# Overflow blocks shared by three tiles, copies that spread the edge fields, and a denser q, k, v stage in a graph layer kernel

## The chip, the cores and the metric

The kernel runs on one core of a Trainium2 chip. The metric is the device time of one execution in microseconds (us). TensorE is called PE, its weight loads PEld, VectorE DVE, ScalarE ACT, GpSimd POOL, and SyncE, which only issues DMAs here, SP. Each engine works through its own instruction stream in order and meets the others at semaphores.

## What is computed

There are 3125 nodes with 256 features and 50000 edges `src`, `dst`, `edge_weight`. A node row is normalised, and three branches use it:

```python
xn = layernorm(x)
gnn = relu(segment_sum(edge_weight[:, None] * xn[dst], src) @ w_gnn)
q, k, v = feature(xn @ wq + bq), feature(xn @ wk + bk), xn @ wv + bv   # feature = elu + 1
mix = (q @ (k.T @ v)) / (q @ sum(k)) @ wo + bo                         # 8 heads of 32
x = x + gnn + mix
x = x + experts(layernorm(x))   # 8 experts 256-512-256 with GELU, top 2 of each token
```

## The kernel before, in words

**Tiles and slots.** The nodes are 25 tiles (`NT`) of 125 rows. Because the segment sum and the product with `w_gnn` commute, the kernel first writes `table = xn @ w_gnn` to DRAM and then sums rows of `table`. For a tile the edges are put into 18 blocks (`C`) of 128 lanes: 17 (`NW`) windows of edges, and one overflow block for what did not fit a window. A sum is one indirect gather of 128 rows of `table` on POOL (L690), and one product on PE with a one-hot matrix of the edge weights (L899, which the hardware runs as two instructions). There are 450 sums. `rows` is a ring of 12 (`RING`) gathered blocks.

**The front**, up to about 239 us, finds the lane of every edge. DVE makes `mask` (which tile an edge belongs to, L1079), waits for the load of `x_in`, takes the moments of tiles 5 to 24 (L1056 to L1063), scans `seen` (L1084), and sums the overflow offsets (`spill_at`, `spill_b`, L1102 and L1103). Then 17 windows follow. In a window w, PE forms prefix counts in two halves (`prefix`, L840 to L846; the second half is the one that ends with L846), DVE turns them into lanes (L1111 to L1120), then writes `hot_lane` (L1126) and the six `fields` (L1135, six instructions), and PE multiplies the two together (`place`, L856 and L859). Between these steps stands the work of a node tile: ACT normalises `x_in` (L732), PE transposes it (`xturn`, L869), ACT copies it to `xn_all` (L742), PE multiplies with `w_gnn` (`gee`, L879), ACT copies to `g_out` (L748), and SP stores it. The order of all of it is that of the numbers in `front()`: each step has a position, and each engine walks the sorted list and takes the steps that are its own. SP, after the last tile, fills the DRAM tensor `extra` with zeros (L579) and waits for that. The front ends with `slots_set`.

**The main plan** (`stages()`) is a sorted list in the same manner; its unit is one sum. q, k, v of tile t stand at position 3 + 3t (`QKV_STEP`), so until position `QKV_END` = 81 each tile comes with three sums. After that come attention, `x2`, routing and experts, pair by pair of tiles. The first three pairs (`WAIT_PAIRS`) end later than their sums: they store their rows to the DRAM tensor `base` and read them back (`basein`); later pairs keep them in `x_keep`. On POOL the gathers share the stream with the `send` of a pair (four indirect stores, L699) and the `give` of an expert block (L709).

Of the kernel before, what the change touches and what calls it, by code (L numbers as in the profile page):

```python
# [22 lines left out]
P = 128  # L23
# [10 lines left out]
SPILL = 8  # L34
LN_SPLIT = 5
WAIT_PAIRS = 3
# [3 lines left out]
NB = NT * C  # L40
HEADS, HD = 8, 32
# [7 lines left out]
RING = 12  # L49
# [44 lines left out]

def update_of(k):

    return next(p for p in range(PAIRS) if k < full_slots(p))


def front():  # L100
# [15 lines left out]
QKV_AT, QKV_STEP = 3, 3  # L116
# [99 lines left out]
def build(nc, x, src, dst, edge_weight, w_gnn, wq, bq, wk, bk, wv, bv, wo, bo, gamma, beta, Wr, br,  # L216
          W1, b1, W2, b2, out):
    ctx = ExitStack()
    with ctx:
# [36 lines left out]
        slot_col = sb("slot_col", [P, NT, C], I32)  # L256

# [21 lines left out]
        over_w = sb("over_w", [P, J], F32, early)  # L279
# [3 lines left out]
        with ExitStack() as placing:  # L283
# [7 lines left out]
            zeros = sb("zeros", [P, 800], F32, placing)  # L291
            src_i = sb("src_i", [P, J], I32, placing)
            tile_i = sb("tile_i", [P, J], I32, placing)
            tile_f = sb("tile_f", [P, J], F32, placing)
            rest = sb("rest", [P, J], F32, placing)
# [5 lines left out]
            below = sb("below", [P, P], F32, placing)  # L301
# [3 lines left out]
            seen = sb("seen", [P, NT, J], BF16, placing)  # L305
            spilled = sb("spilled", [P, NW, NT], F32, placing)
            spill_at = sb("spill_at", [P, NW, NT], F32, placing)
            spill_b = sb("spill_b", [P, NW, NT], BF16, placing)
# [6 lines left out]
            flag = sb("flag", [P, NW, COLS + SPILL], F32, placing)  # L315
# [11 lines left out]

        rows = sb("rows", [P, RING, D])
        onehot = sb("onehot", [P, 2, PART, T])
# [51 lines left out]
        end_at = sb("end_at", [1, NE], I32)  # L381
# [48 lines left out]
        g_stored = [sem(f"g_stored{i}") for i in range(2)]  # L430
        (mask_set, seen_set, spill_set, counted, prefix_mm, half_ranked, hot_set, field_set, placed, place_taken) = map(sem, (
# [5 lines left out]
        slots_set = sem("slots_set")  # L437
# [121 lines left out]
        def _(sp):  # L559
# [96 lines left out]
        def _(pool):  # L656
# [27 lines left out]
            for name, p, q in plan:  # L684
                if name == "sum":
                    x_ = p
                    if x_ >= RING:
                        pool.wait_ge(block_added, x_ - RING + 1)
                        apart(pool, pool_passed)
                    pool.indirect_dma_start(rows[:, x_ % RING, :], None, table,  # L690
                                            bass.IndirectOffsetOnAxis(ap=slot_col[:, x_ // C, x_ % C:x_ % C + 1], axis=0))\
                        .then_inc(row_in[x_ % RING], 16)
# [22 lines left out]
        def _(act):  # L715
# [20 lines left out]
            for name, i, half in front_plan:  # L736
# [6 lines left out]
                if name == "gee":  # L743
# [4 lines left out]
                    act.activation(g_out[0:T, t % 2, :], g_p[0:T, :], ACT.Copy).then_inc(g_copied, 1)  # L748
                if name == "place":
# [75 lines left out]
        def _(pe):  # L825
# [62 lines left out]
            for name, p, q in plan:  # L888
                n = tiles_of(p) if p < PAIRS else 0
                if name == "sum":  # L890
# [7 lines left out]
                    pe.wait_ge(row_in[x_ % RING], 16 * (x_ // RING + 1))  # L898
                    pe.matmul(agg[t % 2][0:T, :], onehot[:, (i * parts_of(0) + part) % 2, x_ % PER_PAIR % PART, :], rows[:, x_ % RING, :],  # L899
# [128 lines left out]
        def _(dve):  # L1028
# [52 lines left out]
            moments(LN_SPLIT, NT, 1)  # L1081
# [14 lines left out]
            s(dve.tensor_tensor(vals[:, 5, 0:J], rest[:, :], vals[:, 4, 0:J], ALU.subtract))  # L1096
# [3 lines left out]
            s(dve.tensor_scalar(spilled[:, :, :], count_w.rearrange("p (w t) -> p w t", w=NW), -float(P), 0.0, ALU.add, ALU.max))  # L1100
            for w in range(1, NW):
# [306 lines left out]
```

## Time and profile before

| what | value |
|---|---|
| three runs | 1136.21, 1137.12, 1140.66 us; median 1137.12 |
| the profiled execution | 1139.93 us, span 1138.0 us |
| granted clock of PE, mean | 0.837 |
| busy share of the span | PE 75%, PEld 58%, DVE 59%, ACT 21%, POOL 55% |
| first gather | 239.35 us |
| idle time of POOL ahead of the gathers | 386.5 us, of it 236.1 before the first |

The profile shows one execution. Busy time leaves out the time in which an engine issues a DMA or handles semaphores, so an engine can be the bound of a stage at less than full share. The granted clock is a share of 2.4 GHz: 1.00 is 2.4 GHz and 0.50 is 1.2 GHz, and between these a stretch holds both.

### The profile page before, as it was taken

The numbers are of one execution on the slowest core, as the hardware profiler recorded it, in microseconds if no ns is written. First come the engines' busy times: TensorE is split into PE (matmuls) and PEld (weight loads), VectorE is DVE, ScalarE is ACT, GpSimd is POOL, SyncE is SP. The second block draws the span as 40 slices with busy tenths as digits, with TensorE's granted clock in tenths as the row PEclk, the third lists the DMA queues.
The fourth block names the chain that finished last, engine by engine and source line by source line (L and its number), as shares of the span: only waits on it lengthen the run. The fifth ranks groups of instructions, "written<-read, shape, count | busy, mean of one in ns | idle before, by whom it ended". The sixth has DMA issues, their size and how long they took to land.

```text
span 1138.0 us, 14896 instructions
## 1 busy us (share of the span) xinstructions
PE 857.4 (75%) x4316; PEld 658.0 (58%) x4316; DVE 666.4 (59%) x1845; ACT 235.5 (21%) x550; POOL 621.7 (55%) x571
## 2 busy tenths in 40 slices
PE   1227766449998577978887788887978887878995
PEld 1115555439997355856665556565756565656774
DVE  6598999946776586565536455464545455552221
ACT  1003310004543120012212111120201121212442
POOL 0000000047777666767777777777777777741332
PEclk9658987769999767579889879697978889878998
DMA  5201121056556733444445444444444454433232
GB/s 157 71 9 33 33 78 54 1 168 194 136 133 165 268 93 97 110 125 118 128 114 131 111 132 117 125 115 124 105 109 123 117 126 114 121 74 72 47 57 33
DMA packets 81313, 120.56 MB, mean 106 GB/s; under 512 B 16593, under 2 KB 62272, under 8 KB 81236
## 3 DMA queue, kind: packets, MB, share of 16 engines
q0 software_dynamic: 36064, 72.86, 26.6%
q1 hardware_dynamic: 40164, 40.53, 11.9%
q10 hardware_dynamic: 5008, 6.22, 1.8%
q8 instruction: 39, 0.64, 0.2%
q14 instruction: 38, 0.31, 0.1%
HBM read 90.96 MB, written 28.55 MB: 105 GB/s over the span
## 4 chain that ended last, share of the span: by engine, by line
PE 38%; DVE 19%; DMA 18%; issue 12%; POOL 10%; ACT 2%; ACTq 1%; SPq 1%; POOLq 1%; DVEq 0%
PE bank L899 11%; DMA rows<-table,slot_col 7%; POOL rows L690 7%; DMA out<-y,x_blk 5%; DVE fields L1135 4%; PE bank L912 4%; DMA x_in<-in_x 3%; POOL out L709 3%; DVE hot_lane L1126 2%; PE bank L909 2%; DVE seen L1084 2%; PE bank L1000 2%; DMA x<-base 2%; PE bank L1009 1%; PE bank L1021 1%
## 5 line engine op out<-in xcount | busy, mean ns | idle before, releaser
L690 POOL DMA_INDIRECT rows<-table,slot_col x450 | 463.0, 1029 | 386.5 <-DVEq L1173 236.1
L899 PE MATMUL bank<-rows,onehot 128*125 128x256 f32 x900 | 304.2, 447 | 89.1 <-DMA rows<-table,slot_col 88.7
L899 PEld LDWEIGHTS bank<-rows,onehot 128*125 128x125 f32 x900 | 172.4, 217 | 138.8 <-DMA rows<-table,slot_col 97.0
L709 POOL DMA_INDIRECT out<-y,x_blk x56 | 91.7, 1638 | 101.3 <-DMA out<-y,x_blk 55.4
L1383 DVE TENSOR_TENSOR h_l<-bank,h_h 128x512 fp32r<-128x512 f32 x56 | 38.7, 691 | 128.7 <-ACT h_h L816 128.6
L699 POOL DMA_INDIRECT routed<-z,to_row x50 | 64.5, 1290 | 23.0 <-issue 21.5
L1188 DVE TENSOR_TENSOR onehot<-lane_row,slot_row 128x750 f32<-128x750 f32 x75 | 70.3, 937 | 8.4 <-PE bank L899 5.3
L1021 PE MATMUL bank<-w2h,h_h 128*128 x224 | 72.4, 323 | 0.0
L1190 DVE TENSOR_TENSOR onehot<-onehot,slot_w 128x750 f32<-128x750 f32 x75 | 70.6, 941 | 2.6
L1135 DVE TENSOR_TENSOR fields<-mask,vals 128x600 bf16<-128x600 bf16 x102 | 70.8, 763 | 0.0
L856 PE MATMUL bank<-fields,hot_lane 128*128 128x150 bf16 x391 | 43.7, 286 | 33.4 <-issue 33.4
L1380 DVE TENSOR_TENSOR x_l<-bank,x_h 128x256 fp32r<-128x256 f32 x56 | 23.3, 417 | 75.3 <-ACT x_h L806 75.3
L1022 PE MATMUL bank<-w2l,h_h 128*128 x224 | 66.4, 296 | 0.0
L1023 PE MATMUL bank<-w2h,h_l 128*128 x224 | 66.3, 296 | 0.0
L856 PEld LDWEIGHTS bank<-fields,hot_lane 128*128 128x128 bf16 x391 | 40.8, 150 | 35.9 <-issue 35.6
L811 ACT ACTIVATE h<-bank 128x512 f32<-128x512 f32 x56 | 33.4, 597 | 131.2 <-PE bank L1002 131.2
L821 ACT ACTIVATE y<-bank,x_blk 128x256 f32<-128x256 f32 x56 | 26.5, 474 | 152.2 <-PE bank L1023 152.2
L1000 PE MATMUL bank<-w1h,x_h 128*128 x112 | 56.0, 500 | 0.0
L879 PE MATMUL bank<-wg_s,xn_all 128*125 128x256 f32 x100 | 35.1, 484 | 20.2 <-ACT xn_all L742 20.2
L1021 PEld LDWEIGHTS bank<-w2h,h_h 128*128 128x128 f32 x224 | 45.4, 202 | 7.6 <-issue 0.9
L1001 PE MATMUL bank<-w1l,x_h 128*128 x112 | 49.4, 441 | 0.0
L1002 PE MATMUL bank<-w1h,x_l 128*128 x112 | 49.3, 441 | 0.0
(243 smaller groups left out, 1512.9 us busy)
## 6 DMA issues: line engine op xcount, KB each, us to landing
x_blk<-routed SPq DMA_DIRECT2D x56, 129.0 KB, 2.8
rows<-table,slot_col POOLq DMA_INDIRECT x450, 3.0
w2l<-in_L_ffn_W SPq DMA_DIRECT2D x8, 512.0 KB, 10.7
w1l<-in_L_ffn_W ACTq DMA_DIRECT2D x8, 512.0 KB
table<-g_out SPq DMA_DIRECT2D x25, 125.0 KB
extra<-zeros SPq DMA_DIRECT2D x8, 390.6 KB
x_keep<-in_x SPq DMA_DIRECT2D x25, 125.0 KB
extra_in<-extra SPq DMA_DIRECT2D x25, 125.0 KB
```

The costliest lines, as they stand in the source:

```text
L690: pool.indirect_dma_start(rows[:, x_ % RING, :], None, table, bass.IndirectOffsetOnAxis(ap=slot_col[:, x_ // C, x_ % C:x_ % C + 1], axis=0))\
L699: pool.indirect_dma_start(routed, bass.IndirectOffsetOnAxis(ap=to_row[0:T, p % 2, b, k:k + 1], axis=0), z[0:T, p % 2, b, k, :], None).then ...
L709: pool.indirect_dma_start(out, bass.IndirectOffsetOnAxis(ap=x_blk[:, k % XBUF, D + 1:ROW].bitcast(I32), axis=0), y[:, k % YBUF, :], None, ...
L856: pe.matmul(place_p[w % 2].rearrange("p (f t) -> p f t", f=FIELDS), hot_lane[:, w % 2, :, j], fields[:, w % 2, :, j // 2, :, j % 2], start ...
L899: pe.matmul(agg[t % 2][0:T, :], onehot[:, (i * parts_of(0) + part) % 2, x_ % PER_PAIR % PART, :], rows[:, x_ % RING, :], start=c == 0, sto ...
L1000: pe.matmul(h_p, x_h[:, k % 2, c, :], high, start=False, stop=False)
L1021: pe.matmul(y_p, h_h[:, c, :], high, start=False, stop=False)
L1022: pe.matmul(y_p, h_h[:, c, :], low, start=False, stop=False)
L1023: m = pe.matmul(y_p, h_l[:, c, :], high, start=False, stop=c == HC - 1)
L1135: m = dve.tensor_tensor(fields[:, w % 2, f, :, :, :], mask[:, :, lo:lo + n].rearrange("p t (a u) -> p a t u", u=2), vals[:, f, lo:lo + n]. ...
L1188: s(dve.tensor_tensor(now, iota_row[:, :].unsqueeze(1).to_broadcast([P, hi - lo, T]), row_of.unsqueeze(2).to_broadcast([P, hi - lo, T]), A ...
L1190: dve.tensor_tensor(now, now, w_of.unsqueeze(2).to_broadcast([P, hi - lo, T]), ALU.mult).then_inc(onehot_set, 1)
```

## The change

Six things change together.

1. *Shared overflow blocks.* The overflow offsets run on over groups of three tiles (`SHARE` = 3), so that one gathered block `spill_rows` serves the overflow of three tiles. The gathers of the overflow block of 16 tiles fall away (434 instead of 450); the 450 products on PE stay. `spill_col` is the sum of three tiles' columns.
2. *Spread copies.* ACT copies a window of `mask`, and of each of the six `vals`, into `mask_pair` and `vals_pair` (seven copies of 128x600, step `spread`), and DVE multiplies the two in one instruction of 128x3600 instead of six of 128x600. Both tensors have one buffer: a spread waits for the `fields` of the window before it, and `fields` waits for its spread.
3. *Order of the front.* The moments of tiles 5 to 24 come after `spill_b` instead of before the scan, and the node tiles stand at other positions: tiles 5 to 24 from position 8 on, every 6.4.
4. *q, k, v every second sum* (`QKV_STEP` = 2), which puts `QKV_END` at 56.
5. *Two pairs* instead of three go by way of `base`.
6. *Room.* `RING` is 10 instead of 12, `zeros` is 200 wide and is read four times over by each of the eight fills, some tensors share memory, and the DVE part of the split of `bias_rows` stands in window 5.

```diff
-WAIT_PAIRS = 3
+WAIT_PAIRS = 2
-RING = 12
+RING = 10
...
+        at.append((10 * w - 5, 4, "spread", w, 0))
     for t in range(NT):
-        at.append((-30 + 4.5 * t, 5, "xturn", t, 0))
-        at.append((-27 + 4.5 * t, 6, "gee", t, 0))
+        x_ = -40 + 4 * t if t < LN_SPLIT else 8 + 6.4 * (t - LN_SPLIT)
+        at.append((x_, 5, "xturn", t, 0))
+        at.append((x_ + 3, 6, "gee", t, 0))
...
-QKV_AT, QKV_STEP = 3, 3
+QKV_AT, QKV_STEP = 3, 2
...
-                sp.dma_start(extra.rearrange("(p a) n -> p (a n)", p=T)[:, k * w:(k + 1) * w], zeros[0:T, 0:w]).then_inc(zeros_out, 16)
+                sp.dma_start(extra.rearrange("(p a) n -> p (a n)", p=T)[:, k * w:(k + 1) * w].rearrange("p (r n) -> p r n", r=4), zeros[0:T, :].unsqueeze(1).to_broadcast([T, 4, w // 4])).then_inc(zeros_out, 16)
...
+                    elif t % SHARE == 0:
+                        g = t // SHARE
+                        if g >= 2:
+                            pool.wait_ge(block_added, (g - 1) * SHARE * C)
+                            apart(pool, pool_passed)
+                        pool.indirect_dma_start(spill_rows[:, g % 2, :], None, table,
+                                                bass.IndirectOffsetOnAxis(ap=spill_col[:, g:g + 1], axis=0)).then_inc(spill_in[g % 2], 16)
...
+                if name == "spread":
+                    w = i
+                    lo, n = w * COLS, COLS + 1
+                    if not w:
+                        act.wait_ge(vals_set, 1)
+                    if w:
+                        act.wait_ge(field_set, w)
+                    act.activation(mask_pair[:, :, :, :], mask[:, :, lo:lo + n].rearrange("p t (a u) -> p a t u", u=2), ACT.Copy)
+                    for f in range(FIELDS):
+                        m = act.activation(vals_pair[:, f, :, :, :],
+                                           vals[:, f, lo:lo + n].rearrange("p (a u) -> p a u", u=2).unsqueeze(2).to_broadcast([P, n // 2, NT, 2]), ACT.Copy)
+                    m.then_inc(spread_set, 1)
...
-            moments(LN_SPLIT, NT, 1)
...
+            s(dve.tensor_reduce(spill_sum[:, :], spilled[:, :, :].rearrange("p w t -> p t w"), AX.X, ALU.add))
+            n = NT // SHARE * SHARE
+            first, sums = (a.rearrange("p (g i) -> p g i", i=SHARE) for a in (spill_at[:, 0, 0:n], spill_sum[:, 0:n]))
+            for i in range(1, SHARE):
+                s(dve.tensor_tensor(first[:, :, i], first[:, :, i - 1], sums[:, :, i - 1], ALU.add))
...
+            moments(LN_SPLIT, NT, 1)
...
-                    for f in range(FIELDS):
-                        m = dve.tensor_tensor(fields[:, w % 2, f, :, :, :], mask[:, :, lo:lo + n].rearrange("p t (a u) -> p a t u", u=2),
-                                              vals[:, f, lo:lo + n].rearrange("p (a u) -> p a u", u=2).unsqueeze(2).to_broadcast([P, n // 2, NT, 2]),
-                                              ALU.mult)
-                    m.then_inc(field_set, 1)
+                    dve.wait_ge(spread_set, w + 1)
+                    dve.tensor_tensor(fields[:, w % 2, :, :, :, :].rearrange("p f a t u -> p f (a t u)"),
+                                      mask_pair[:, :, :, :].rearrange("p a t u -> p (a t u)").unsqueeze(1).to_broadcast([P, FIELDS, (COLS + 1) * NT]),
+                                      vals_pair[:, :, :, :, :].rearrange("p f a t u -> p f (a t u)"), ALU.mult).then_inc(field_set, 1)
```

ACT before, in the front about window 2: it works on node tiles (`x_in`, `xn_all`, `g_out` are one tile's three steps) and takes the result of a window (`places`) between them.

```order
L752 ACTIVATE places<-bank 128x150 [waits placed]
L732 ACTIVATE x_in<-x_in,rs 125x256 [waits x_ready]
L742 ACTIVATE xn_all<-bank 128x2x125 [waits xn_turned]
L748 ACTIVATE g_out<-bank 125x256 [waits g_stored0,g_mm]
```

The same engine in the change, window 2 from its spread on:

```order
L788 ACTIVATE places<-bank 128x150 [waits placed]
L780 ACTIVATE mask_pair<-mask 128x600 [waits field_set]
L782 ACTIVATE vals_pair<-vals 128x600 x6
L772 ACTIVATE g_out<-bank 125x256 [waits g_stored0,g_mm]
L756 ACTIVATE x_in<-x_in,rs 125x256 [waits x_ready]
L766 ACTIVATE xn_all<-bank 128x2x125 [waits xn_turned]
```

The seven copies now stand ahead of the next tile's `x_in`, and they wait for `field_set`, which DVE gives at the end of `fields` of window 1.

PE before, the prefix counts of window 3: a transposition and a `gee` stand ahead of the second half, as they do in the change.

```order
L840 MATMUL bank<-seen,ones_b 128x275 [waits half_ranked]
L841 MATMUL bank<-mask,below_b 128x275
L879 MATMUL bank<-wg_s,xn_all 125x256 [waits g_copied,xn_t_set]
L879 MATMUL bank<-wg_s,xn_all 125x256
L840 MATMUL bank<-seen,ones_b 128x300 [waits half_ranked]
L841 MATMUL bank<-mask,below_b 128x300
L845 MATMUL bank<-mask,big_b 128x200
L846 MATMUL bank<-spill_b,ident_b 128x200
```

PE in the change, window 2: the transposition L905 stands between the two halves of the prefix counts, and waits for `x_normed` from ACT.

```order
L876 MATMUL bank<-seen,ones_b 128x275 [waits half_ranked]
L877 MATMUL bank<-mask,below_b 128x275
L905 MATMUL bank<-ident,x_in 128x125 [waits xn_t_set,x_normed]
L905 MATMUL bank<-ident,x_in 128x125
L876 MATMUL bank<-seen,ones_b 128x300 [waits half_ranked]
L877 MATMUL bank<-mask,below_b 128x300
L881 MATMUL bank<-mask,big_b 128x200
L882 MATMUL bank<-spill_b,ident_b 128x200
```

In the change every window from 1 to 13 has such a transposition between its spread and its second half; windows 0, 14, 15 and 16 have none. Tile by tile they are 5, 7, 8, 10, 11, 13, 14, 16, 18, 19, 21, 22 and 24.

## Rows read from the trace of the kernel before

**Rows 1.** Windows: busy time (instructions) of each engine by stretch, then PE's granted clock:

```profile
core 0: us, PE busy (x) PEld busy (x) DVE busy (x) ACT busy (x) POOL busy (x), PEclk, DMA share, GB/s
...
85.00:204.00 119.00, 80.05 (x591) 64.31 (x591) 111.17 (x178) 26.11 (x66) 0.00 (x0) 0.84 0.14 47
...
239.00:357.00 118.00, 109.38 (x636) 98.82 (x637) 74.49 (x143) 50.23 (x152) 92.03 (x85) 0.94 0.62 170
357.00:497.00 140.00, 102.20 (x410) 79.91 (x408) 94.51 (x340) 18.84 (x36) 95.92 (x91) 0.70 0.51 152
497.00:1000.00 503.00, 415.91 (x1898) 301.53 (x1897) 257.77 (x824) 85.66 (x179) 391.23 (x356) 0.87 0.46 118
```

**Rows 2.** Timeline of DVE before the windows: start, duration, what, [idle before]:

```profile
23.32 4.37 DVE L1079 TENSOR_SCALAR mask<-tile_b 128x391 bf16<-128x391 bf16 x25
...
42.13 6.63 DVE L1056 BATCH_NORM_STATS2 stat<-x_in 125x6 f32<-125x256 f32 x20 [14.44 <-DMA x_in<-in_x]
...
52.93 21.67 DVE L1084 TENSOR_TENSOR_SCAN seen<-first_not,mask 128x391 bf16<-128x391 bf16 x25
...
82.47 0.39 DVE L1103 TENSOR_SCALAR spill_b<-spill_at 128x425 bf16<-128x425 f32 x1
```

**Rows 3.** Timeline of DVE: `fields` of windows 0, 13 and 16:

```profile
87.37 3.66 DVE L1135 TENSOR_TENSOR fields<-mask,vals 128x600 bf16<-128x600 bf16 x6
...
199.17 4.69 DVE L1135 TENSOR_TENSOR fields<-mask,vals 128x600 bf16<-128x600 bf16 x6
...
224.82 3.63 DVE L1135 TENSOR_TENSOR fields<-mask,vals 128x600 bf16<-128x600 bf16 x6
```

**Rows 4.** Groups of DVE instructions from 85 to 228 us:

```profile
L1135 DVE TENSOR_TENSOR fields<-mask,vals 128x600 bf16<-128x600 bf16 x102 | 70.8, 763 | 0.0
L1126 DVE TENSOR_TENSOR hot_lane<-lane_of,key 128x3968 bf16<-128x3968 bf16 x17 | 39.0, 2293 | 0.6
```

**Rows 5.** Groups of ACT instructions of two sizes, whole span:

```profile
L785 ACT ACTIVATE w1h<-w1l 128x1024 fp32r<-128x1024 f32 x8 | 8.1, 1045 | 7.0 <-DMA w1l<-in_L_ffn_W 7.0
L796 ACT ACTIVATE z<-z 125x512 f32<-125x512 f32 x12 | 7.5, 622 | 0.0
```

**Rows 6.** Timeline of all engines in window 3:

```profile
107.64 0.36 ACT L748 ACTIVATE g_out<-bank 125x256 f32<-125x256 f32 x1
107.91 0.59 ACT L732 ACTIVATE x_in<-x_in,rs 125x256 f32<-125x256 f32 x1
...
108.55 0.43 PE L869 MATMUL bank<-ident,x_in 125*128 125x125 f32 x2 [0.98 <-ACT x_in L732]
...
109.46 1.13 PE L879 MATMUL bank<-wg_s,xn_all 128*125 128x256 f32 x4 [0.20 <-ACT xn_all L742]
...
110.79 0.25 PE L846 MATMUL bank<-spill_b,ident_b 128*128 128x200 bf16 x1
...
111.08 0.47 DVE L1111 TENSOR_REDUCE rank_f<-bank 128x12 f32<-128x300 f32 x1 [1.34 <-PE bank L846]
...
112.59 2.29 DVE L1126 TENSOR_TENSOR hot_lane<-lane_of,key 128x3968 bf16<-128x3968 bf16 x1
```

**Rows 7.** Timeline of PE in window 0, the same `gee` at another clock:

```profile
87.28 2.07 PE L879 MATMUL bank<-wg_s,xn_all 128*125 128x256 f32 x4 [0.47 <-ACT xn_all L742]
```

**Rows 8.** Windows: the stretch of the zero fills:

```profile
154.00:184.00 30.00, 18.50 (x147) 16.16 (x144) 28.55 (x48) 1.18 (x4) 0.00 (x0) 0.72 0.30 112
```

**Rows 9.** Chain that ended last, near its start (start, us, what):

```profile
7.27 34.77 DMA x_in<-in_x
```

**Rows 10.** Timeline of PE in the q, k, v stage:

```profile
302.58 1.03 PE L899 MATMUL bank<-rows,onehot 128*125 128x256 f32 x4
...
303.45 1.05 PE L909 MATMUL bank<-xn_all,w_in 128*128 128x125 f32 x8
```

**Rows 11.** Groups of POOL from 357 to 497 us (idle before them last):

```profile
L690 POOL DMA_INDIRECT rows<-table,slot_col x79 | 83.0, 1051 | 37.7 <-issue 21.1 <-PE bank L899 16.6
```

**Rows 12.** Groups of POOL from 497 to 1000 us:

```profile
L690 POOL DMA_INDIRECT rows<-table,slot_col x288 | 290.4, 1008 | 87.8 <-issue 74.4 <-PE bank L899 13.4
```

**Rows 13.** Timeline of POOL: the longest idle time of the third pair:

```profile
433.20 0.95 POOL L690 DMA_INDIRECT rows<-table,slot_col  x1 [4.07 <-PE bank L899]
```

More of the change, by code:

```diff
@@ L34 @@
 SPILL = 8
+SHARE = 3
 LN_SPLIT = 5
-WAIT_PAIRS = 3
+WAIT_PAIRS = 2
 BIG = 65536.0
@@ L40 @@
 NB = NT * C
+GROUPS = -(-NT // SHARE)
 HEADS, HD = 8, 32
@@ L92, in full_slots, with sum_of @@
     return max(0, -(-(2 * 2 * T * (p + 1) - NE * (P - 1)) // P))
+def sum_of(r):
+    return r // NW * C + r % NW
 def update_of(k):
@@ L256, in build @@
         slot_col = sb("slot_col", [P, NT, C], I32)
+        spill_col = sb("spill_col", [P, GROUPS], I32)
         early = ExitStack()
@@ L294, in build @@
             tile_f = sb("tile_f", [P, J], F32, placing)
+            over_w = tile_f
             rest = sb("rest", [P, J], F32, placing)
@@ L300, in build @@
             big_b = sb("big_b", [P, P], BF16, placing)
-            below = sb("below", [P, P], F32, placing)
+            below = rest[:, 0:P]
             below_b = sb("below_b", [P, P], BF16, placing)
@@ L436, in build @@
             "over_step"))
-        slots_set = sem("slots_set")
+        slots_set, cols_set = sem("slots_set"), sem("cols_set")
+        spill_in = [sem(f"spill_in{i}") for i in range(2)]
         row_in = [sem(f"row_in{c}") for c in range(RING)]
@@ L897, in _ @@
                         pe.wait_ge(onehot_set, i * parts_of(0) + part + 1)
-                    pe.wait_ge(row_in[x_ % RING], 16 * (x_ // RING + 1))
-                    pe.matmul(agg[t % 2][0:T, :], onehot[:, (i * parts_of(0) + part) % 2, x_ % PER_PAIR % PART, :], rows[:, x_ % RING, :],
+                    if c < NW:
+                        r = t * NW + c
+                        pe.wait_ge(row_in[r % RING], 16 * (r // RING + 1))
+                        from_rows = rows[:, r % RING, :]
+                    else:
+                        g = t // SHARE
+                        pe.wait_ge(spill_in[g % 2], 16 * (g // 2 + 1))
+                        from_rows = spill_rows[:, g % 2, :]
+                    pe.matmul(agg[t % 2][0:T, :], onehot[:, (i * parts_of(0) + part) % 2, x_ % PER_PAIR % PART, :], from_rows,
                               start=c == 0, stop=c == C - 1).then_inc(block_added, 1)
@@ L1158, in _ @@
             dve.wait_ge(place_taken, NW + 1)
-            dve.scalar_tensor_tensor(slot_col[:, :, :], by_slot(1), float(P // 2), by_slot(2), ALU.mult, ALU.add)
+            dve.scalar_tensor_tensor(slot_col[:, :, :], by_slot(1), float(P // 2), by_slot(2), ALU.mult, ALU.add).then_inc(cols_set, 1)
             dve.tensor_copy(slot_row[:, :, :], by_slot(0))
+            n = NT // SHARE * SHARE
+            dve.wait_ge(cols_set, 1)
+            with nc.allow_low_precision(reason="row numbers under 3125 with zeros"):
+                dve.tensor_reduce(spill_col[:, 0:n // SHARE], slot_col[:, 0:n, NW].rearrange("p (g i) -> p g i", i=SHARE), AX.X, ALU.add)
+                dve.tensor_reduce(spill_col[:, n // SHARE:], slot_col[:, n:NT, NW].rearrange("p (g i) -> p g i", g=1), AX.X, ALU.add)
             s(dve.tensor_tensor(slot_w[:, :, :], by_slot(3), by_slot(4), ALU.add))
```

36 lines of the change are left out of this document (20 added, 16 removed).

## The prediction, on record before the kernel ran

> **What bounds the kernel now.** I read the busy time by stretch first, then the timeline inside each stretch, and the idle time of POOL last. From 85 to 204 us DVE is busy for 111 of 119 us [rows 1]: the windows are DVE's, and PE waits for it. Before them DVE stands idle for 14.4 us, waiting for the load of `x_in`, with the scan behind that wait [rows 2]. From 239 to 357 us, the q, k, v stage, PE is busy for 109 of 118 us [rows 1]. After that no engine is full, and the reader has to look at POOL. From 497 to 1000 us its 288 gathers take 1.008 us each and the idle time ahead of them is 87.8 us, which is 0.305 us each [rows 12]: POOL never waits, it only pays a fixed gap, and 356 instructions with their gaps fill the stretch (391 us busy [rows 1] and 356 times 0.305 us, 109 us, are 500 of 503). So a gather costs 1.31 us there. From 357 to 497 us the gathers have 37.7 us of idle time for 79, 13.6 us more than the gap [rows 11]: here POOL also stalls.
>
> **The start of the front.** The scan no longer stands behind the load. It can begin when `mask` ends, at 27.7 us, instead of 52.9 [rows 2]: 25.2 us earlier. The moments (42.13 to 52.93, 10.8 us [rows 2]) now stand between `spill_b` and the first window, with the load long done. A reduction of 425 columns and two small additions are new; I take 1.0 us for them (a reduction of 300 columns takes 0.47 [rows 6]). The end of `spill_b`, 82.9 us, becomes 58.7, the moments bring it to 69.5. From there to the end of `fields` of window 0 it was 8.2 us (91.03 less 82.86 [rows 2, 3]); with the shorter `fields` below, 6.5. So window 0 ends at 76.0 instead of 91.0: **minus 15.0 us**.
>
> **A window's own costs.** The one multiplication of 3600 is priced by `hot_lane`, also bf16 in long runs: 2.293 us for 3968 [rows 4], so 2.08 us, against six of 0.59 to 0.78 (3.63 and 4.69 a window [rows 3]). The other end is the old pace, 600 in 0.763 [rows 4], 4.6 us a window. I take 2.08, as the operands have the form of `hot_lane`. A copy of 600 columns on ACT: 622 ns for 512 and 1045 for 1024 [rows 5] give 0.826 ns a column and 695 ns for 600; neighbours overlap by 0.09 (107.64 plus 0.36 against 107.91 [rows 6]), so seven take 4.3 us. The bounds are 3.0 and 5.6.
>
> **The loop that the change closes.** Follow window 2 through the three orders shown. The spread waits for `fields` of window 1. The tile's `x_in` stands behind the spread on ACT. The transposition waits for `x_in`. The second half of the prefix counts stands behind the transposition on PE. Lanes, `hot_lane` and `fields` of window 2 wait for that half on DVE, and the next spread waits for `fields`. Nothing in this ring overlaps; before, the ring did not exist, since `fields` waited for no copy. A turn costs:
> - spread 4.3 us, handing over 0.15;
> - from the end of the spread to the end of the prefix half, 3.1 us where a `gee` stands in it (107.91 to 111.04 [rows 6]), about 2.0 where only the transposition does (0.28 of `g_out`, 0.64 of `x_in`, 0.45, and 0.62 of the half). Over the 13 windows that have it, by the orders, 37 us at the clock of window 3. At 1.2 GHz `gee` takes 2.07 instead of 1.13 [rows 6, 7] and the sum is 53. The granted clock was 0.84 with PE busy for 80 of 119 us [rows 1], and PE will be less busy in a longer window; I take the middle, 45 us, 3.45 a window;
> - from there to the end of `hot_lane` 3.84 us (111.04 to 114.88 [rows 6]), and `fields` 2.08.
>
> That is 13.8 us a window, 180 us for windows 1 to 13. Before, they took 203.86 less 91.03, 112.8 us, 8.7 each [rows 3]: **plus 67 us**. Even with copies that cost nothing the turn is 9.5 us, not below what it replaces.
>
> **Windows 14 to 16** have no tile. DVE's part alone is 2.0 plus 2.29 plus 2.08, 6.4 us, and the ring of spread and `fields` 6.5; three take 19.7 instead of 24.6 (228.45 less 203.86 [rows 3]): **minus 4.9 us**. Two reductions for `spill_col`, about 0.5 us, stand in the tail: **plus 0.5**. `bias_rows` leaves the tail, but PE's last `place` hides it there already: 0.
>
> **The zero fill** starts behind the last tile, now at about 252 us instead of 154, and the gathers would start at 287. Before, 3.2 MB took the 30 us from 154 to 184, at 112 GB/s with the stores beside them [rows 8]; at that rate it ends at 282, in time. The pieces are 800 bytes now, not 3200. The slow end is the load of `x_in`, 2.56 MB in 34.8 us [rows 9], by which the fill takes 43.5 and ends at 296. SP would be 9 us late, and DVE would feel about 4 of it through the stores of q. I take 0, bounds 0 and 9. The Trainium skill, page "DMA: Bandwidth & Descriptors", Specifications, puts the smallest transfer at line rate at 512 bytes; by it the pieces cost nothing and the sum keeps its 0, by the load's row the sum gains 4. No row of before has 800-byte pieces alone.
>
> **The q, k, v stage.** PE bounds it. Two sums' four products take 0.87 us (302.58 to 303.45 [rows 10]), so one less per tile saves 0.435 us, 25 times: **minus 10.9 us**.
>
> **The stage behind it** pays for that. At its start POOL had issued 85 gathers [rows 1] for 78 sums; now 53 sums are done, and the ring of 10 lets it be at about position 64. Up to position 162, where 497 us stood, it issued 77; now 98, less the overflow gathers of tiles 4, 5, 7 and 8, so 94. Seventeen more at 1.05 plus 0.30 us [rows 11]: **plus 23 us**. The stall of 13.6 us loses the 3.8 us that the third pair's read of `base` cost (4.07 less the gap [rows 13]). With two buffers fewer, each of the other stalls may grow by up to 2.7 us; I take 3 for all: **minus 1**. If all of the added gathers fell into stalls the stage would gain, at most 13.6; bounds plus 10 and plus 32.
>
> **From 497 us on**, the overflow gathers of ten tiles fall away at 1.31 us [rows 12]: **minus 13.1 us**. POOL is the bound, so all of it counts, unless PE (416 of 503 us busy [rows 1]) takes over; then nothing does. The end from 1000 us on does not change.
>
> **The sum.** -15.0 + 67 - 4.9 + 0.5 + 0 - 10.9 + 23 - 1 - 13.1 is +45.6 us. On the profiled execution, 1139.9 us, that is 1185.5; its distance to the median of the runs, 2.8 us, brings it to **1183 us**.
>
> **Rivals.**
> - *The ring is open* (faster). If the copies run beside DVE's work and tiles wait for nobody, a window costs 6.5 us, the front changes by -15 - 13 times 2.2 - 4.9, 48 us less, and with the main part's -2 the time is 1087. For it: ACT is busy for only 26 of 119 us [rows 1]. Against it: the three orders. The front breaks even at a turn of 10.2 us, that is, with spread and prefix part together at 4.1 us instead of 7.75. Chance 6%.
> - *Cheap ring, good main part* (no change). Copies at 3.0 us and the high clock give a turn of 11.9, plus 42 for the 13 windows, so 22 for the front; with every term of the main part at its low end, about -22, the time is 1137. Chance 5%.
> - *`fields` at the old pace.* 2.5 us more in 17 windows, 43 us: 1226. Chance 8%.
> - *Ring and PE take the main part.* The ring of 10 and PE as the bound turn -2 into +20: 1205. Chance 13%.
> - The forecast: 68%.
>
> **Range and chances.** The spread's bounds (3.0 to 5.6 us a turn) are -17 and +17 us, the clock +-8, the main part -15 and +15. Together they reach from 1155 to 1215; 1155 to 1218 leaves out the first three rivals and little else. About 0.5% is what a measurement of this kernel can tell from no change. Faster 0.06, within it 0.05, slower 0.89.
>
> **What would show it.** The scan should start near 28 us, and the first `fields` end near 76. The spread should be seven copies in 4.3 us, `fields` one instruction of 2.1, the distance between two `fields` 13 to 15 us in windows 1 to 13 and 6.5 at the end; DVE's idle time should stand before L1159, released by PE, and PE's before the transposition, released by ACT. The first gather should come near 287 us. The q, k, v stage should take about 3.9 us a tile, with POOL's idle time in it above the gap. From 500 us on gathers should still have only the gap of 0.3 us. The forecast is wrong if the windows come faster than 11 us, or if POOL's idle time before its gathers stays the same in a longer middle stage.

## The result and the profile after

The change takes 1198.92 us (median of four runs, 1195.68 to 1205.88), the kernel before 1136.66 beside it: 1.0549 times before, interval 1.0495 to 1.0603. That is about 62 us slower where the forecast said 46. The profiled execution took 1197.62 us, its span is 1195.9, so the growth of 57.9 us in the span (from 1138.0) is what can be taken apart.

I cut both spans at four events that every kernel here has: POOL's first gather, the end of the last product of q, k, v, and the gathers of position 162 (first of tile 9) and 448 (position 18t + c is block c of tile t).

| stretch | before | after | difference | predicted |
|---|---|---|---|---|
| to the first gather (the front) | 239.3 | 288.5 | +49.2 | +47.6 |
| to the last q, k, v product (the stage) | 119.2 | 114.6 | -4.6 | -10.9 |
| to position 162 (behind the stage) | 138.1 | 165.8 | +27.7 | +22 |
| to position 448 | 495.1 | 479.3 | -15.8 | -13.1 |
| to the end | 146.3 | 147.7 | +1.4 | 0 |

Windows of the change by stretch, with the columns of [rows 1]:

```profile
76.00:251.00 175.00, 90.04 (x565) 70.09 (x566) 72.51 (x99) 84.74 (x163) 0.00 (x0) 0.71 0.05 14
...
288.00:404.00 116.00, 104.80 (x601) 93.81 (x602) 64.26 (x128) 48.95 (x154) 62.13 (x60) 0.92 0.48 143
404.00:569.00 165.00, 117.39 (x476) 90.02 (x475) 107.97 (x360) 23.25 (x42) 114.74 (x109) 0.74 0.48 143
569.00:1057.00 488.00, 403.59 (x1861) 293.00 (x1859) 256.77 (x817) 82.49 (x173) 381.31 (x346) 0.88 0.46 118
```

In the windows of the front PE is busy for 90 of 175 us and ACT for 85. DVE, which had 111 of 119 us [rows 1], is at 72.5 of 175. Where every engine has this much room, the thing to look for is a ring of waits.

**The start.** DVE in the change: the scan begins at 27.51 us (52.93 in [rows 2]), and the moments come after `spill_b`:

```profile
27.51 2.70 DVE L1126 TENSOR_TENSOR_SCAN seen<-first_not,mask 128x391 bf16<-128x391 bf16 x3
...
58.35 0.39 DVE L1150 TENSOR_SCALAR spill_b<-spill_at 128x425 bf16<-128x425 f32 x1
58.65 6.63 DVE L1099 BATCH_NORM_STATS2 stat<-x_in 125x6 f32<-125x256 f32 x20
...
74.10 2.03 DVE L1184 TENSOR_TENSOR fields<-mask_pair,vals_pair 128x3600 bf16<-128x3600 bf16 x1
```

**The windows.** Groups of DVE, PE and ACT from 76 to 251 us:

```profile
L1184 DVE TENSOR_TENSOR fields<-mask_pair,vals_pair 128x3600 bf16<-128x3600 bf16 x13 | 26.3, 2026 | 0.0
L1159 DVE TENSOR_REDUCE rank_f<-bank 128x11 f32<-128x275 f32 (+1 forms) x25 | 11.4, 455 | 99.4 <-PE bank L877 63.8 <-PE bank L882 35.5
...
L905 PE MATMUL bank<-ident,x_in 125*128 125x125 f32 x40 | 12.1, 399 | 100.2 <-ACT x_in L756 100.2
...
L782 ACT ACTIVATE vals_pair<-vals 128x600 bf16<-128x600 bf16 x78 | 47.4, 686 | 0.0
L780 ACT ACTIVATE mask_pair<-mask 128x600 bf16<-128x600 bf16 x13 | 10.5, 810 | 38.1 <-DVE fields L1184 38.1
```

Read the last column as a ring: DVE waits 99.4 us for PE's prefix counts, PE waits 100.2 us for ACT's `x_in`, and ACT waits 38.1 us for DVE's `fields`. One turn of it, window 4, is seen in the timeline of all engines:

```profile
115.81 2.02 DVE L1184 TENSOR_TENSOR fields<-mask_pair,vals_pair 128x3600 bf16<-128x3600 bf16 x1
...
117.87 0.73 ACT L780 ACTIVATE mask_pair<-mask 128x600 bf16<-128x600 bf16 x1 [2.07 <-DVE fields L1184]
118.51 3.65 ACT L782 ACTIVATE vals_pair<-vals 128x600 bf16<-128x600 bf16 x6
...
122.33 0.59 ACT L756 ACTIVATE x_in<-x_in,rs 125x256 f32<-125x256 f32 x1
122.97 0.68 PE L905 MATMUL bank<-ident,x_in 125*128 125x125 f32 x2 [6.33 <-ACT x_in L756]
...
124.13 0.35 PE L882 MATMUL bank<-spill_b,ident_b 128*128 128x200 bf16 x1
...
124.52 0.47 DVE L1159 TENSOR_REDUCE rank_f<-bank 128x12 f32<-128x300 f32 x1 [6.32 <-PE bank L882]
...
128.24 2.02 DVE L1184 TENSOR_TENSOR fields<-mask_pair,vals_pair 128x3600 bf16<-128x3600 bf16 x1
```

From the end of one `fields` (117.83) to the end of the next (130.26) are 12.4 us; over windows 1 to 13 the mean is 13.9.

**The zero fill.** SP's DMA queue in the change:

```profile
253.86 27.52 SPq L595 DMA_DIRECT2D extra<-zeros  x8
291.65 0.31 SPq L605 DMA_DIRECT2D x_keep<-in_x  x1
...
307.26 2.45 SPq L627 DMA_DIRECT2D q_dram<-q_out  x2
```

SP comes free at 291.65, 3 us behind the first gather, and the first stores of q, which stand behind SP's eight loads of `w2l`, are issued at 307. DVE then waits for such a store before it can write the next `q_out`, and behind it PE and POOL stand still at the head of the stage:

```profile
317.61 0.42 DVE L1273 SCALAR_TENSOR_TENSOR q_out<-q_exp,q_pos 128x250 f32<-128x250 f32 x1 [7.26 <-DMA q_dram<-q_out]
...
321.29 0.95 POOL L708 DMA_INDIRECT rows<-table,slot_col  x1 [5.63 <-PE bank L942]
325.71 0.95 POOL L708 DMA_INDIRECT rows<-table,slot_col  x1 [3.48 <-PE bank L942]
```

**Behind the stage** there is a stall that before did not have in this form. Timeline of the change, ACT, DVE, PE and POOL:

```profile
420.25 1.06 ACT L821 ACTIVATE w2h<-w2l 128x1024 fp32r<-128x1024 f32 x1 [14.81 <-issue]
421.34 1.23 DVE L1289 TENSOR_TENSOR w2l<-w2l,w2h 128x1024 fp32r<-128x1024 f32 x1 [10.29 <-ACT w2h L821]
...
423.58 0.68 PE L977 MATMUL bank<-ident,attn 125*128 125x125 f32 x2 [10.19 <-DVE attn L1298]
...
425.90 1.80 POOL L708 DMA_INDIRECT rows<-table,slot_col  x1 [8.26 <-PE bank L942]
```

ACT issues the eight loads of `w1l` (12 us), a copy of an expert's w2 stands behind them, DVE's half of that split waits for the copy, and attention stands behind DVE's half. The eight splits of w2 are at positions 20 + 6i (i is the expert), 20 to 62. All of them stood ahead of `QKV_END` = 81; with `QKV_END` = 56 the last two do not.

### The profile page after: what moved, and what is told of

Read it like the earlier page. It is cut to its first block, busy times and chain, and to the rows that moved or that the text cites. A ratio compares the mean times of both kernels' runs of the same rounds, so it can differ in the third digit from the quotient of the medians.

```text
span 1195.9 us, 14911 instructions
## 1 busy us (share of the span) xinstructions
PE 862.9 (72%) x4316; PEld 659.3 (55%) x4316; DVE 634.9 (53%) x1765; ACT 308.3 (26%) x669; POOL 601.3 (50%) x555
## 3 DMA queue, kind: packets, MB, share of 16 engines
q1 hardware_dynamic: 42649, 40.01, 11.4%
## 4 chain that ended last, share of the span: by engine, by line
PE 41%; DVE 16%; DMA 14%; issue 12%; POOL 8%; ACT 7%; ACTq 1%; POOLq 0%; DVEq 0%; SPq 0%
PE bank L942 10%; DMA rows<-table,slot_col 9%; POOL rows L708 6%; ACT vals_pair L782 5%; PE bank L955 3%; DVE fields L1184 3%; PE bank L1043 2%; PE bank L1064 2%; POOL out L733 2%; PE bank L1052 2%; DVE seen L1126 2%; PE bank L1044 2%; PE bank L1045 2%; PE bank L952 2%; PE bank L1066 2%
## 5 line engine op out<-in xcount | busy, mean ns | idle before, releaser
L708 POOL DMA_INDIRECT rows<-table,slot_col x425 | 436.0, 1026 | 464.5 <-DVEq L1224 285.2
L942 PE MATMUL bank<-rows,onehot 128*125 128x256 f32 x850 | 289.8, 448 | 102.6 <-DMA rows<-table,slot_col 101.9
L942 PEld LDWEIGHTS bank<-rows,onehot 128*125 128x125 f32 x850 | 160.8, 216 | 155.1 <-DMA rows<-table,slot_col 124.8
L905 PE MATMUL bank<-ident,x_in 125*128 125x125 f32 x50 | 14.7, 391 | 120.4 <-ACT x_in L756 120.4
L905 PEld LDWEIGHTS bank<-ident,x_in 125*128 125x128 f32 x50 | 7.1, 187 | 126.4 <-ACT x_in L756 105.3
L1159 DVE TENSOR_REDUCE rank_f<-bank 128x11 f32<-128x275 f32 (+1 forms) x34 | 15.5, 455 | 100.4 <-PE bank L877 63.8
L782 ACT ACTIVATE vals_pair<-vals 128x600 bf16<-128x600 bf16 x102 | 62.0, 686 | 0.0
L915 PE MATMUL bank<-wg_s,xn_all 128*125 128x256 f32 x100 | 42.5, 568 | 18.8 <-ACT xn_all L766 18.7
L842 ACT ACTIVATE x_h<-bank 128x256 fp32r<-128x256 f32 x56 | 21.2, 379 | 105.9 <-PE bank L1030 105.9
```

The costliest lines, as they stand in the source:

```text
L708: pool.indirect_dma_start(rows[:, r % RING, :], None, table, bass.IndirectOffsetOnAxis(ap=slot_col[:, t, c:c + 1], axis=0)).then_inc(row_i ...
L782: m = act.activation(vals_pair[:, f, :, :, :], vals[:, f, lo:lo + n].rearrange("p (a u) -> p a u", u=2).unsqueeze(2).to_broadcast([P, n // ...
L915: m = pe.matmul(g_p[0:T, :], xn_all[:, k, t * T:(t + 1) * T], wg_s[:, k, :], start=k == 0, stop=k == KD - 1)
```

## The experiments

Each row is one kernel's profiled execution, cut at the same four events; the ratio is to the kernel before, timed beside it on the same chip (medians of before 1136.7 to 1141.4 us). Two profiled executions lie off their kernel's median, by more than the others: that of e3 took 1152.8 us (median 1162.8), that of e10 1207.9 (median 1199.5).

| kernel | ratio [interval] | front | stage | behind it | 162 to 448 | end |
|---|---|---|---|---|---|---|
| before | 1 | 239.3 | 119.2 | 138.1 | 495.1 | 146.3 |
| the change | 1.0549 [1.0495, 1.0603] | 288.5 | 114.6 | 165.8 | 479.3 | 147.7 |
| e1 no spread copies | 0.9935 [0.9903, 0.9967] | 226.6 | 109.2 | 165.8 | 482.3 | 146.1 |
| e2 tiles behind the counts | 1.0474 [1.0417, 1.0530] | 287.3 | 109.6 | 167.2 | 481.0 | 144.8 |
| e3 two copies of seven | 1.0227 [1.0172, 1.0283] | 246.2 | 115.5 | 165.7 | 477.8 | 146.0 |
| e4 old middle | 1.0364 [1.0311, 1.0418] | 289.7 | 124.5 | 136.9 | 482.5 | 146.7 |
| e5 w2 splits early | 1.0566 [1.0537, 1.0595] | 289.0 | 115.3 | 167.8 | 480.5 | 147.7 |
| e6 zero fills early | 1.0559 [1.0529, 1.0589] | 298.4 | 108.7 | 167.2 | 481.0 | 145.6 |
| e7 gathered again | 1.0649 [1.0615, 1.0683] | 289.6 | 114.4 | 169.2 | 491.9 | 144.1 |
| e8 old copies and middle, fills early | 1.0047 [1.0019, 1.0075] | 258.8 | 118.8 | 134.0 | 486.7 | 145.7 |
| e9 old copies and middle | 0.9751 [0.9727, 0.9775] | 225.0 | 118.9 | 137.3 | 486.0 | 146.4 |
| e10 w1 late | 1.0513 [1.0487, 1.0540] | 289.1 | 114.1 | 167.4 | 489.6 | 146.0 |
| e11 three pairs | 1.0537 [1.0497, 1.0576] | 289.3 | 116.2 | 169.2 | 482.0 | 145.5 |

### e1: without the spread copies

```diff
-        at.append((10 * w - 5, 4, "spread", w, 0))
...
-                    dve.wait_ge(spread_set, w + 1)
-                    dve.tensor_tensor(fields[:, w % 2, :, :, :, :].rearrange("p f a t u -> p f (a t u)"), ...
+                    for f in range(FIELDS):
+                        m = dve.tensor_tensor(fields[:, w % 2, f, :, :, :], mask[...], vals[...], ALU.mult)
```

> The change without the spread copies: fields are six multiplications again, every position stays. Theory A (a ring of spread, tile step on ACT, transposition, prefix half, hot_lane and fields sets the pace of windows 1 to 13): the ring is open, a window falls from 13.9 to about 8.6 us, the last fields end near 215 us instead of 277, and the whole takes about 1137 us. Theory B (the moved tile positions and moments cost the time, the copies are hidden on ACT): windows stay at 13 us or more and the time stays near 1198 us.

The median is 1131.97 us, and theory A holds: the ring is the copies' doing. Without them the front is 61.9 us shorter, a window takes 8.6 us, and the rest of the change, all together, is a little faster than before. DVE is full again (groups of DVE from 78 to 216 us of this kernel):

```profile
L1182 DVE TENSOR_TENSOR fields<-mask,vals 128x600 bf16<-128x600 bf16 x97 | 67.8, 767 | 0.0
...
L1156 DVE TENSOR_REDUCE rank_f<-bank 128x11 f32<-128x275 f32 (+1 forms) x32 | 14.5, 454 | 3.3 <-PE bank L874 0.9 <-PE bank L879 0.2
```

Its idle time ahead of the prefix counts is 3.3 us where the change had 99.4. The six multiplications of a window take 4.16 us from the start of the first to the end of the last, 2.1 us more than the one, and windows 1 to 13 are still some 5 us shorter each.

### e2: node tiles behind the second half of the counts

```diff
-        x_ = -40 + 4 * t if t < LN_SPLIT else 8 + 6.4 * (t - LN_SPLIT)
+        x_ = -40 + 4 * t if t < LN_SPLIT else 10 * ((t - LN_SPLIT) // 2 + 1) + 3 + 0.4 * ((t - LN_SPLIT) % 2)
...
-        at.append((x_ + 3, 6, "gee", t, 0))
+        at.append((x_ + 0.2, 6, "gee", t, 0))
```

> The change with the copies kept, but the node tiles 5 to 24 stand behind the second prefix half of their window, two by two, so that PE's counts wait for no tile. Theory A (the ring through PE's order): ACT's own work remains as the bound, 16 spreads of 4.3 us, 20 tiles of 3.0 and the waits at places, about 160 us for windows 1 to 16 instead of 201, so about 1158 us. Theory C (ACT is simply full, in whatever order its work stands): no change, near 1198 us.

The front did not gain (287.3 against 288.5; the total, 1191.9 us, gained 8.5 by the ratios, of it 5.0 in the stage, since here the fills are done before the first gather). So the theory that this one order makes the ring has failed. The profile says what took its place: windows 2 to 11, with two tiles each, take about 16 us, and the three without tiles 6.5. Between the `fields` of windows 2 and 3 the timeline has:

```profile
100.04 0.38 ACT L772 ACTIVATE g_out<-bank 125x256 f32<-125x256 f32 x1 [2.16 <-PE bank L915]
100.32 0.59 ACT L756 ACTIVATE x_in<-x_in,rs 125x256 f32<-125x256 f32 x1
100.97 0.68 PE L905 MATMUL bank<-ident,x_in 125*128 125x125 f32 x2 [0.96 <-ACT x_in L756]
...
102.11 2.07 PE L915 MATMUL bank<-wg_s,xn_all 128*125 128x256 f32 x4 [0.47 <-ACT xn_all L766]
103.98 3.08 PE L892 MATMUL bank<-fields,hot_lane 128*128 128x150 bf16 x23
...
107.83 0.30 PE L876 MATMUL bank<-seen,ones_b 128*128 128x275 bf16 x1
...
108.03 0.30 ACT L788 ACTIVATE places<-bank 128x150 bf16<-128x150 f32 x1 [3.42 <-PE bank L895]
...
108.95 0.86 ACT L780 ACTIVATE mask_pair<-mask 128x600 bf16<-128x600 bf16 x1
```

Copies, two tiles of 4.2 us (ACT and PE pass each other the work, and `gee` takes 2.07 us at a granted clock of 0.50), and `place` now follow one another on ACT and PE, and the next prefix counts stand behind all of it. It is a ring again, through `places` instead of through the transposition. The second theory, that ACT is simply full, has the time but not the reason: between the ends of these two `fields` (98.6 to 115.4 us) ACT is busy for 7.9 of 16.8 us and waits in each of these steps. What e2 shows is that moving the tiles is not enough to make copies, tiles and windows overlap. No order in which they do was found.

### e3: only two of the seven copies

```diff
-                    for f in range(FIELDS):
+                    for f in range(0 if not w else FIELDS - 1, FIELDS):
                         m = act.activation(vals_pair[:, f, :, :, :],
```

> From window 1 on the spread copies the mask and only the last of the six vals, so the other fields hold window 0's values and the placing is not the reference's: two copies instead of seven. Theory A: each turn of windows 1 to 13 is shorter by five copies, 3.0 us, 39 us in all, the last three windows stay at 6.4 us as DVE bounds them: about 1159 us. Theory C' (the copies overlap other work in part): less than 20 us is gained.

The median is 1162.81 us, 37 less than the change by the ratios, and the front of the profiled execution fell by 42.3 us. In windows 1 to 13 the spread falls from 4.4 to 1.4 us and the turn from 13.9 to 10.8: each copy is worth its own time, which is what a ring without overlap does. The 10.8 us are still above the 8.7 before, and less the two copies they are 9.4, near the 9.5 that the prediction gave for copies that cost nothing.

### e4: the old q, k, v step and three pairs

```diff
-WAIT_PAIRS = 2
+WAIT_PAIRS = 3
...
-QKV_AT, QKV_STEP = 3, 2
+QKV_AT, QKV_STEP = 3, 3
```

> The change with q, k, v every third sum and three pairs by way of base, as before; shared blocks, ring of 10 and front stay. Theory M (the denser q, k, v stage leaves POOL idle and puts gathers behind it): from the first gather to position 162 it takes about 256 us instead of 280, the whole about 1174 us. Theory R (the shorter ring is what costs the middle): no change, near 1198 us.

The denser stage is a loss by itself: with the old one the kernel takes 1180.29 us, 21 less than the change by the ratios, a little short of theory M's 25. The stage is 9.9 us longer (124.5), what follows it 28.9 us shorter (136.9). Theory R fails: with the ring of 10 kept, POOL's idle time beyond the gap of 0.305 us in the part behind the stage is 17.7 us, where before has 16.7.

### e5 and e10: taking the stall behind the stage apart

```diff
-        at.append((20 + 6 * i, 7, "split", i, 1))
+        at.append((14 + 5 * i, 7, "split", i, 1))
```

> The change, with the splits of w2 at positions 14 + 5i instead of 20 + 6i, so that all eight stand ahead of QKV_END = 56, as they stood ahead of 81 in the kernel before. Theory: the idle time of 8.3 us of POOL at 425.9 us in the changed kernel is made by this order (a w2h copy waits on ACT behind the issue of the loads of w1, 12 us; the DVE part of the split, and with it attention, waits for that copy). Then it goes, the distance from the first gather to position 162 falls from 280.4 to about 272 us, and the time from 1199 to about 1191. Rival: the stage is bound by its gathers alone, and the stall only moves to the next link: within 2 us of 1199.

The rival was right (1202.81 us, within 2 of the change by the ratios): the 8.3 us became two stalls of 3.2 and 6.7 us. Timeline of e5, behind the stage:

```profile
421.71 0.38 ACT L825 ACTIVATE attn_t<-bank 128x250 f32<-128x250 f32 x1 [14.44 <-issue]
...
425.85 0.95 POOL L708 DMA_INDIRECT rows<-table,slot_col  x1 [3.19 <-PE bank L942]
430.12 0.42 DVE L1308 TENSOR_TENSOR x<-bank,x 125x256 f32<-125x256 f32 x1 [13.59 <-DMA x<-base]
...
433.55 0.95 POOL L708 DMA_INDIRECT rows<-table,slot_col  x1 [6.74 <-PE bank L942]
```

I took both to lead back to the loads of w1, so e10 moved those:

```diff
-    at.append((QKV_END, 1, "w1in", 0, 0))
+    at.append((QKV_END + 12, 1, "w1in", 0, 0))
...
-        at.append((QKV_END + 14 + 2 * i, 7, "split", i, 0))
+        at.append((QKV_END + 36 + 2 * i, 7, "split", i, 0))
```

> The change, with the w2 splits at 14 + 5i (as in the run where they were early) and the loads of w1 12 positions later, their splits 22 later. Theory: in the run with early w2 splits the idle time of POOL only moved on to two links behind the same loads: attn_t waited 14.4 us while ACT issued them, and the sum of x waited 13.6 us for the read of base, which shares the DMA engines with their 4 MB. With the loads later, the distance from the first gather to position 162 falls by 8 to 10 us from 283 (that run) and the time is about 1192 where that run had 1203. Rival: the stage is full of gathers and the loads find another victim: 1201 or more, the distance above 280.

The part behind the stage stayed at 167.4 us. One stall of 12.7 us stands there now, again behind a read of `base`:

```profile
448.15 0.42 DVE L1308 TENSOR_TENSOR x<-bank,x 125x256 f32<-125x256 f32 x1 [10.29 <-DMA x<-base]
...
451.57 0.95 POOL L708 DMA_INDIRECT rows<-table,slot_col  x1 [12.70 <-PE bank L942]
```

Its median, 1199.46 us, is far from the 1192 of the theory. Its ratio lies a little under e5's, but the intervals overlap, and its trace shows no gain. The stalls come and go, the 166 to 169 us do not. Whether the loads of w1 are what holds up `base` in both kernels is not shown.

### e6: the zero fills ahead of tile 10's store

```diff
+                if name == "gee" and i == 10:
+                    sp.wait_ge(zeros_set, 1)
+                    for k in range(8):
...
-            sp.wait_ge(zeros_set, 1)
-            for k in range(8):
```

> The change, with SP's eight zero fills issued ahead of the store of tile 10 instead of behind the store of tile 24. Theory: in the changed kernel the fills hold SP until 291.7 us, so the first stores of q come late and POOL stands idle for 5.6 us at 321.3; with the fills out of the way that idle time goes, and the time is about 1193. Rival: PE bounds that stage and works the same products in any case, the stall is one of POOL alone: 1198. The other side: the fills delay the stores of tiles 10 to 13 in the front, which has no time to spare in its ring: about 1203, with the last fields later than 276.8 us.

The theory and the other side came true together, and they cancel (1202.13 us); the rival did not, as the stage became shorter. It fell to 108.7 us, which is where the forecast's 10.9 us stand: the late fills cost it 5.9. POOL's longest idle time in it is 2.6 us, where the change has 5.6. The front grew by 9.9, since the stores of `table` now queue behind the fills, and ACT waits in the ring:

```profile
160.45 0.38 ACT L772 ACTIVATE g_out<-bank 125x256 f32<-125x256 f32 x1 [9.18 <-DMA table<-g_out]
```

### e7: the price of the shared gathers

```diff
-                    elif t % SHARE == 0:
+                    else:
                         g = t // SHARE
...
-                        pool.indirect_dma_start(spill_rows[:, g % 2, :], None, table,
+                        pool.indirect_dma_start(spill_rows[:, t % 2, :], None, table,
```

> The change, with the shared overflow block gathered anew for every tile (450 gathers again, the same rows, the same result): the price of the 16 shared gathers alone. Theory, as in the prediction: ten of them behind position 162 at 1.31 us (13.1 us), four in the middle stage at 1.35 (5.4 us), two in the q, k, v stage under PE (0): 1199 + 18.5 = 1217. Rival: PE is near its bound there and POOL's gathers no longer set the end, so the 16 cost less than half: under 1208.

Between position 162 and 448 the ten gathers cost 12.6 us (491.9 less 479.3), the predicted 13.1 nearly to the point: POOL is the bound there, and PE does not take over. Behind the stage the four cost 3.4 of an expected 5.4. The end gave 3.6 back. The ratios differ by 0.0100, 11.4 us, with an uncertainty of about 0.006, so the total (1212.41 us) lies between the two expectations; the stretches tell them apart, the total does not.

### e8 and e9: the parts that gain, put together

e8 joins the edits of e1, e4 and e6, with a tile every 4.5 positions. e9 is e8 with the fills behind the last tile and the tile positions of the change:

```diff
-                if name == "gee" and i == 10:
-                    sp.wait_ge(zeros_set, 1)
-                    for k in range(8):
...
-        x_ = -40 + 4 * t if t < LN_SPLIT else 8 + 4.5 * (t - LN_SPLIT)
+        x_ = -40 + 4 * t if t < LN_SPLIT else 8 + 6.4 * (t - LN_SPLIT)
```

> Of the change only the shared overflow blocks, the late moments and the smaller ring stay: no spread copies (six multiplications again), q, k, v every third sum, three pairs by way of base; node tiles 5 to 24 every 4.5 from position 8 on, zero fills ahead of the store of tile 10. Theory: the parts add up. Without spread copies the time was 0.9935 of before (1132); the old middle stage brought 18.6 us, the zero fills about 2: 1111. Rival: the old middle stage saved its 18.6 us only by taking away the lateness of the zero fills, which this front does not have: about 1122.

The sum did not hold: e8 took 1145.65 us, where the theory had 1111 and the rival 1122. One row of its timeline names why:

```profile
135.18 0.39 ACT L769 ACTIVATE g_out<-bank 125x256 f32<-125x256 f32 x1 [26.43 <-DMA table<-g_out]
```

The fills, early, held the front for some 30 us (258.8 against 226.6 in e1): the window with this wait took 38.3 us, and the other twelve of windows 1 to 13 took 8.9 on average, against 8.6 in e9. So the denser tiles cost a few us at most. Its other stretches are those expected.

> Of the change the shared overflow blocks, the late moments, the tile positions (every 6.4 from 8 on) and the ring of 10 stay; no spread copies (six multiplications), q, k, v every third sum, three pairs by way of base; the zero fills stand behind the last tile again. Theory: the early zero fills alone held up the front of the run before this one (its fields of one window ended 38 us after the one before), and with them back the first gather comes near 227 us instead of 258.8, the main part stays as it was there, and the parts add up: 0.9935 times 0.9825 of before, 1113 us where before is 1140. Rival: the denser tile positions cost those us, or the late fills now delay the stores of q: above 1125.

1112.41 us (1108.84 to 1115.31, five runs) where before has 1139.76: the parts add up (0.9935 times 0.9825 is 0.9761), and this version beats both kernels. Against before its span is 24.4 us shorter: 14.3 in the front, 9.1 between positions 162 and 448, 1 in between. The 9.1 are less than ten gathers at 1.31 us, since POOL's idle time beyond the gap is 5.9 us there and was 3.5 before.

### e11: three pairs alone

```diff
-WAIT_PAIRS = 2
+WAIT_PAIRS = 3
```

> The change, with three pairs by way of base (WAIT_PAIRS = 3) and q, k, v still every second sum. The run with both of before's values was 19 us faster than the change. Theory: the q, k, v step makes those 19 us, and the third pair's read of base costs or gives at most 3: 1200 to 1206 where the change has 1203. Rival: attention of the third pair, which falls with two pairs before its sums into the crowded stage, makes at least half: below 1194.

The median is 1201.81 us (1.0537 against the change's 1.0549), no difference that these runs can tell. So the 21 us of e4 are the q, k, v step's.

## Why the prediction was right or wrong

1. **The start of the front, -15.0.** Right. First `fields` end at 76.1 us, predicted 76.0; the scan began at 27.5. e9 shows 14.3 us less at the first gather, without the copies.
2. **A window's own costs.** Right. One `fields` took 2.03 us (2.08), a copy 686 ns (695), a spread 4.36 us (4.3).
3. **The ring, +67.** Right in mechanism and size. One term was in part luck: the 45 us for the prefix part are the middle between two clocks, and the granted clock of the windows was 0.71. The mean turn was 13.92 us (13.8): handover 0.05, spread 4.36, from there to the prefix half 3.63 (3.45), to the end of `hot_lane` 3.84, `fields` 2.03. Windows 1 to 13 took 181.0 us (180). e1 shows that the copies make it, e3 that each of them counts in full. What the prediction did not see is how firm it is: e2 opens the ring at the place the prediction named, and it closes elsewhere.
4. **Windows 14 to 16, -4.9, and the tail, +0.5.** Right: 19.7 us for the three, as predicted, and the front is off by 1.6 us in all.
5. **The zero fill, 0.** This step failed. The fills took until about 291 us, and late stores of q made the stage 5.9 us longer, inside the bounds of 0 and 9 but not at the end that the sum used. The term went by the rate of the old fills, 112 GB/s over 30 us. The new ones took 37.8 us (253.86 to 291.65, when SP goes on), and in e8, with little beside them, moved 97 GB/s. The old step shows the same cost: its stage takes 124.5 us with late fills (e4) and 118.9 with fills in time (e9). The Trainium skill, page "DMA: Bandwidth & Descriptors", Specifications, puts the smallest transfer at line rate at 512 bytes. Read as "pieces of 800 bytes cost nothing", this did not hold here. It does not test the figure itself: the DMA engines were busy for only 0.34 of the time in e8, so by this view the engines were not what held the fills.
6. **The q, k, v stage, -10.9.** Right by itself: 3.93 us a tile behind the late stores, as predicted, and a stage of 108.7 to 109.6 us where the fills are in time (e1, e2, e6), 10 us under before.
7. **The stage behind it, +23 and -1.** The mechanism was right and the size was off: +27.7. The term that was mis-sized is "seventeen more at 1.05 plus 0.30 us". The rows of POOL from the last product of q, k, v to position 162, before (359.6 to 496.5 us) and then in the change (403.6 to 568.8), count it:

```profile
L690 POOL DMA_INDIRECT rows<-table,slot_col x76 | 78.8, 1036 | 36.8 <-issue 20.8 <-PE bank L899 16.0
L699 POOL DMA_INDIRECT routed<-z,to_row x12 | 15.0, 1251 | 6.7 <-issue 6.7
...
L708 POOL DMA_INDIRECT rows<-table,slot_col x94 | 97.0, 1032 | 43.9 <-PE bank L942 23.7 <-issue 20.2
L723 POOL DMA_INDIRECT routed<-z,to_row x12 | 15.8, 1316 | 6.4 <-issue 6.1 <-PE bank L942 0.3
L715 POOL DMA_INDIRECT spill_rows<-table,spill_col x2 | 1.9, 956 | 0.6 <-PE bank L942 0.3 <-issue 0.3
```

Before had 76 gathers in it, not 77, and the change 96, not 94: POOL stood at position 62 when the stage ended, not at 64. That is twenty more, 27.0 us at the forecast's price. Idle time beyond 0.305 us an instruction went from 16.7 to 18.0, so the -1 is a +1.3. Together they are 28.3 of the measured 27.7. Taking off four overflow gathers was right; e7 puts them back and pays 3.4 us. The ring of 10 cost little here, since with the old step the idle time beyond the gap is 16.6 to 18.2 us (e4, e8, e9).

8. **From 497 us on, -13.1.** Right in mechanism: -15.8, and 12.6 in e7. The 2.7 us more are the small stalls that before had there: POOL's idle time beyond the gap fell from 3.5 to 0.4 us. With the old step some of it is back, and the gain is 8.4 to 12.6 us (e8, e9, e4).
9. **The end, 0.** +1.4. Over all kernels it lay between 144.1 and 147.7 us with no edit to it.

So 5.9 of the missing 12.3 us are the fills and 5.7 the part behind the stage; the rest is small, of both signs. Of the rivals, neither an open ring nor `fields` at the old pace came. "Ring and PE take the main part" foretold 1205 us, nearer to the measured 1199 than the forecast's 1183, but not by its mechanism: the main part lost to late fills and to more gathers behind the stage, and PE was not the bound in the stretch of 569 to 1057 us (404 of 488 us busy, where POOL's 346 instructions with a gap of 0.305 us each fill 487).

The larger fact is in points 6 and 7 together. The stage saved 10 us because 25 sums were taken out of it. A sum less there saves PE's 0.435 us, and the same sum later costs POOL's 1.35. The forecast's terms, without the four shared gathers, price this exchange at a loss of 16.5 (21 gathers at 1.35, less 10.9 and 1). It is a loss of 19 us in the stretches (the change against e4, e1 against e9) and of 21 by the ratios.

## What to carry to other kernels

Before work moves to an engine that looks idle, write down what waits for what, in issue order, around one turn of the loop: with one buffer and a wait in each direction, as here, every microsecond of the new work lies on the path, however empty the engine. Thinning the work of a stage pays only if the engine that takes it up later has room; here POOL had none, and the gap of 0.3 us per gather counts as its load too. And judge an added wait by stretches cut at common events: of the stalls removed or moved here (e5, e6, e10) none shortened the total.

## What the runs showed that I had not expected

**Issuing small pieces takes long.** SP was held for 27.52 us by eight fills of 800-byte pieces, for 12.10 us by the same 3.2 MB in pieces of 3200. SP's queue before:

```profile
154.09 12.10 SPq L579 DMA_DIRECT2D extra<-zeros  x8
```

In e8 the fills had the DMA engines nearly to themselves (windows view of e8):

```profile
98.00:134.00 36.00, 10.85 (x59) 7.89 (x59) 15.95 (x26) 3.33 (x9) 0.00 (x0) 0.64 0.34 97
```

The engines were busy for 0.34 of the time at 97 GB/s, so by this view they were not what held the fills. The Trainium skill, page "Perfetto Trace Analysis", What "DMA-bound" means, says that slices on an issuing engine's DMA track are descriptor generation and not data movement. The 27.5 us for four times the pieces agree with it in direction: with them the issue took over twice as long for the same bytes. Whether the issue alone set the rate is not shown.

**A stall's length is no measure of its worth.** The 8.3 us at 425.9 us could be turned into 3.2 and 6.7, or into one of 12.7, and the stretch around it did not follow: it lies within 165.7 to 169.2 us in the nine kernels with the dense stage, and within 134.0 to 138.1 in the four without it, before among them.
